# Alternating the key bank in the first steps, a reordered prologue, and a rebuilt tail in a fused perceiver layer

### What is the reference?

```python
x = x + xattn(layernorm(x), ctx_1024)        # 16 heads of 16, 12544 keys, softmax
x = x + linear_attn(layernorm(x))            # feature map max(x,0)+min-exp, gated
# third layer, on z = layernorm(x), no weight:
def rmsnorm(x, w):
    rms = jnp.sqrt(jnp.mean(x * x, axis=-1, keepdims=True) + EPS)
    return w * (x / rms)
def moe_ffn(x, router_w, w1, w2, w3):
    probs = jax.nn.softmax(xt @ router_w, axis=-1)
    topv, topi = jax.lax.top_k(probs, TOPK)
    topv = topv / jnp.sum(topv, axis=-1, keepdims=True)
    ...
    ye = jnp.einsum('eti,eih->eth', jax.nn.silu(h1) * h3, w2)
    out = jnp.einsum('te,eth->th', combine, ye)
h = z + attention(rmsnorm(z, attn_norm_w), wq, wk, wv, wo, freqs_cis)   # causal, rope
x = x + h + moe_ffn(rmsnorm(h, ffn_norm_w), router_w, w1, w2, w3)
```

### What does the change do?

- Keys 4 and 6 are projected into bank 6, the others still into bank 0. The projection of keys 4 to 7 waits for VectorE to have read the keys two before, not one. The 12 unread matmuls of each early step are removed.
- In the prologue the context copy of step 1 and the wv split come before the copies of keys 0, values 0 are projected before keys 1, and the first two maxima groups before values 2.
- In the third layer the scale of layer norm and RMS norm together is one inverse root of `var * (1 + EPS_RMS) + EPS_LN * EPS_RMS`; the layer norm's own root and `xl` are computed later, while the causal probabilities are turned.
- The product with the values puts queries on partitions directly (17 columns for each head), so the copy `oT` and four transposes are removed; three of the four copies of `pT` are now on VectorE.
- The high parts of the first two experts are computed ahead of the causal softmax on ScalarE, and GpSimd's low parts begin once `kbd` is done.
- The router compares logits instead of probabilities, normalises once, and the residual add to `hres` is moved behind the first expert's gate. More `keep_busy` matmuls stand in four places.

```diff
@@ -78,6 +78,10 @@
+def other_key_bank(n):
+    return n % 2 == 0 and LEAD <= n < LEAD + LAG - 1
 def score_banks(k):
@@ -236,6 +239,9 @@
         turn_bank = [B[2], B[3], B[1]]
+        def key_bank(n):
+            return B[6] if other_key_bank(n) else B[0]
@@ -379,6 +385,7 @@
+            pool.wait_ge(S["dve_c_kbd"], 2 * DC)
             for e in range(2):
@@ -454,18 +461,18 @@
             act.activation(ident_r[:, :], ident, ACT.Copy).then_inc(S["act_ident"], 1)
-            keys_high(0)
             context_high(1)
...
             act.activation(wv[:, 0, :, :], w["xv"][:, :, :], ACT.Copy).then_inc(S["act_wkvh"], 1)
+            keys_high(0)
             first_keys_half()
+            values_out(0)
+            context_high(2)
             keys_high(1)
...
                            ).then_inc(S["act_q0"], 1)
-            values_out(0)
-            context_high(2)
             values_out(1)
@@ -494,6 +501,16 @@
+            def highs(e, i):
+                for which in range(2):
+                    for c in range(DC):
+                        last = act.activation(high13[:, i, which, c, :], w13[which][:, e, c, :], ACT.Copy)
+                    last.then_inc(S["act_m_high"], 1)
+            act.wait_ge(S["experts_loaded"], 1)
+            highs(0, 0)
+            highs(1, 1)
             act.wait_ge(S["pe_c_qkT"], 2)
@@ -503,23 +520,12 @@
                 last.then_inc(S["act_c_exp"], 1)
-            for g in (1, 3):
-                act.wait_ge(S["pe_c_pT"], g + 1)
-                act.activation(pT[:, GH * g:GH * (g + 1), :],
-                               B[g][:, :].rearrange("p (h q) -> p h q", q=P), ACT.Copy).then_inc(S["act_c_pT"], 1)
-            def highs(e, i):
-                for which in range(2):
-                    for c in range(DC):
-                        last = act.activation(high13[:, i, which, c, :], w13[which][:, e, c, :], ACT.Copy)
-                    last.then_inc(S["act_m_high"], 1)
-            act.wait_ge(S["experts_loaded"], 1)
-            highs(0, 0)
-            highs(1, 1)
+            act.wait_ge(S["pe_c_pT"], GROUPS)
+            act.activation(pT[:, GH * (GROUPS - 1):H, :], B[GROUPS - 1][:, :].rearrange("p (h q) -> p h q", q=P), ACT.Copy
+                           ).then_inc(S["act_c_pT"], 1)
             act.wait_ge(S["dve_m_sub"], 1)
-            act.activation(small[:, 8:16], small[:, 8:16], ACT.Exp).then_inc(S["act_m_exp"], 1)
+            act.activation(small[:, 8:16], small[:, 192:200], ACT.Exp).then_inc(S["act_m_exp"], 1)
@@ -616,12 +622,12 @@
                 if not swapped and i == 0:
-                    pe.wait_ge(S["kl_ready"], n)
+                    pe.wait_ge(S["kl_ready"], n - 1 if LEAD < n < LEAD + LAG else n)
                 if swapped and i == 0:
...
                     keys_placed(n - LEAD + 1)
-                last = pe.matmul(k_bank[:, cols], wk[rows, pw, c, t * P:(t + 1) * P], cparts[n % 2][rows, pc, c, :],
+                last = pe.matmul(key_bank(n)[:, cols], wk[rows, pw, c, t * P:(t + 1) * P], cparts[n % 2][rows, pc, c, :],
                                  start=not swapped and i == 0, stop=swapped and i % 6 == 5, skip_group_check=True)
@@ -707,12 +713,6 @@
                 max_product(n, 2 * m + 1, 1)
-            def fill(n):
-                for _ in range(n):
-                    pe.matmul(sc_bank[2][:, 0:SK], ident_r[top, :], qM[top, 0:2, :], start=True, stop=True)
@@ -804,6 +804,10 @@
             project(xnT, ["xq"], B[5]).then_inc(S["pe_q"], 1)
+            pe.wait_ge(S["dve_wkvl"], 2)
+            for j in range(2):
+                for half in range(2):
+                    values(0, j, half)
             for t in range(2):
@@ -815,28 +819,30 @@
                 last.then_inc(S["pe_qT"], 1)
-            pe.wait_ge(S["dve_wkvl"], 2)
-            for n in range(2):
-                for j in range(2):
-                    for half in range(2):
-                        values(n, j, half)
+            for j in range(2):
+                for half in range(2):
+                    values(1, j, half)
             for t in range(2):
...
             pe.wait_ge(S["act_q0"], 1)
+            early_maxima(0, 0)
+            early_maxima(0, 1)
             for j in range(2):
...
                 if t < LAG:
-                    early_maxima(t, 0)
-                    early_maxima(t, 1)
+                    if t:
+                        early_maxima(t, 0)
+                        early_maxima(t, 1)
+                    else:
+                        pe.wait_ge(S["cl_ready"], LEAD + 1)
                     for b in range(NB - 1):
...
                             turn_max(b)
-                    fill(12)
                     project_both(t + LEAD, False, 0, 5)
@@ -958,7 +964,7 @@
             project(xnT, ["fv"], B[2]).then_inc(S["pe_c_proj"], 1)
-            keep_busy(6)
+            keep_busy(8)
             pe.wait_ge(S["dve_c_qk"], 1)
@@ -974,21 +980,29 @@
                               start=True, stop=True).then_inc(S["pe_c_scores"], 1)
+            keep_busy(6, B[3])
+            def causal_values(g):
+                if g < GROUPS - 1:
+                    pe.wait_ge(S["dve_c_pT"], g + 1)
+                else:
+                    pe.wait_ge(S["act_c_pT"], 1)
+                for h in range(GH * g, GH * (g + 1)):
+                    last = pe.matmul(B[5][:, 2 * HD * h:2 * HD * h + VW], pT[:, h, :], vaug[:, h, :], start=True, stop=True)
+                return last
             for g in range(GROUPS):
...
                 last.then_inc(S["pe_c_pT"], 1)
-            pe.wait_ge(S["dve_c_pT"], 2)
-            pe.wait_ge(S["act_c_pT"], 2)
-            for g in range(GROUPS):
-                for r in range(GH):
-                    last = pe.matmul(B[4][32 * r:32 * r + VW, g * P:(g + 1) * P], vaug[:, GH * g + r, :],
-                                     pT[:, GH * g + r, :], start=True, stop=True)
-            last.then_inc(S["pe_c_pv"], 1)
-            pe.wait_ge(S["dve_c_oT"], 1)
-            for g in range(GROUPS):
-                last = pe.transpose(B[5][:, g * P:(g + 1) * P], oT[:, g, :], ident)
+                if g < 2:
+                    keep_busy(3, B[3])
+                elif g == 2:
+                    causal_values(0)
+            for g in range(1, GROUPS):
+                last = causal_values(g)
             last.then_inc(S["pe_c_o"], 1)
@@ -1051,6 +1065,7 @@
             up(0, 1, 0)
+            keep_busy(10)
             turn(0, 0)
@@ -1173,6 +1188,9 @@
             turned(xnT, B[4], "pe_xnT", "dve_xnT")
+            dve.wait_ge(S["act_wkvh"], 2)
+            dve.tensor_tensor(wv[:, 1, :, :], w["xv"][:, :, :], wv[:, 0, :, :].bitcast(F32), ALU.subtract
+                              ).then_inc(S["dve_wkvl"], 1)
             keys_low(0)
@@ -1186,9 +1204,6 @@
                                      ALU.mult, ALU.subtract).then_inc(S["dve_qparts"], 1)
-            dve.wait_ge(S["act_wkvh"], 2)
-            dve.tensor_tensor(wv[:, 1, :, :], w["xv"][:, :, :], wv[:, 0, :, :].bitcast(F32), ALU.subtract
-                              ).then_inc(S["dve_wkvl"], 1)
             dve.wait_ge(S["pe_qT"], 1)
@@ -1291,17 +1306,13 @@
                                      ).then_inc(S["dve_c_xn"], 1)
-            variance()
-            root_guess(ln_var, ln_root)
+            dve.tensor_scalar(rms_half, var, -0.5 * (1.0 + EPS_RMS), -0.5 * EPS_LN * EPS_RMS, ALU.mult, ALU.add)
+            link(dve.tensor_scalar(rms_var, var, 1.0 + EPS_RMS, EPS_LN * EPS_RMS, ALU.mult, ALU.add))
+            root_guess(rms_var, c_scale)
             turned(xnT, B[0], "pe_c_xnT", "dve_c_xnT")
-            root_steps(ln_half, ln_root, ln_tmp)
-            link(dve.tensor_scalar(square, ln_root, ln_root, var, ALU.mult, ALU.mult))
-            dve.tensor_scalar(rms_half, square, EPS_RMS, -0.5, ALU.add, ALU.mult)
-            link(dve.tensor_scalar(rms_var, square, EPS_RMS, None, ALU.add))
-            root_guess(rms_var, rms_root)
-            root_steps(rms_half, rms_root, rms_tmp)
-            link(dve.tensor_scalar(c_scale, rms_root, ln_root, None, ALU.mult))
+            root_steps(rms_half, c_scale, rms_tmp)
             dve.memset(vaug[:, :, HD:VW], 1.0)
@@ -1318,7 +1329,6 @@
             dve.tensor_scalar(vaug[:, :, 0:HD], B[2][:, 0:D].rearrange("p (h d) -> p h d", d=HD), c_scale, None, ALU.mult)
-            dve.tensor_scalar(xl[:, :], x2[:, :], mean, ln_root, ALU.subtract, ALU.mult)
             dve.wait_ge(S["pe_c_qkT"], 1)
@@ -1347,12 +1357,16 @@
                 minus_max(g)
-            for g in (0, 2):
+            for g in range(GROUPS - 1):
                 dve.wait_ge(S["pe_c_pT"], g + 1)
...
                                 B[g][:, :].rearrange("p (h q) -> p h q", q=P)).then_inc(S["dve_c_pT"], 1)
-            dve.wait_ge(S["pe_c_pv"], 1)
-            dve.tensor_copy(oT[:, :, :], B[4][:, :].rearrange("p (g q) -> p g q", q=P)).then_inc(S["dve_c_oT"], 1)
+            variance()
+            root_guess(ln_var, ln_root)
```

(35 more changed lines are left out.)

### What did one profiled run look like?

The page is one execution under the profiler, slowest core; times in us unless marked ns, Lnnn a source line. Parts: engine busy times, 40 slices in busy tenths (PEclk is TensorE's granted clock), DMA queues, the critical chain, the costliest instruction groups (busy, mean ns, idle before and its releaser), DMA issues.

```text
span 533.4 us, 19592 instructions
## 1 busy us (share of the span) xinstructions
PE 504.4 (95%) x8408; PEld 459.6 (86%) x8408; DVE 386.6 (72%) x712; ACT 346.4 (65%) x688; POOL 90.0 (17%) x75
## 2 busy tenths in 40 slices
PE   7898999999999999999999999999989989775997
PEld 7888899999999999999999999999877878564886
DVE  5488877777877777787787877787774347938574
ACT  3422687787778878878788787877766720162663
POOL 6761101111111110110110111110000000052000
PEclk9999999999999999999999999999999999869899
DMA  6554544343344434434434344432380079900000
GB/s 200 163 170 150 162 146 140 121 141 125 123 156 148 133 126 138 148 117 160 132 127 144 119 150 137 147 107 91 132 279 4 3 250 377 320 1 1 2 0 10
DMA packets 44630, 70.65 MB, mean 132 GB/s; under 512 B 6784, under 2 KB 15104, under 8 KB 44416
## 3 DMA queue, kind: packets, MB, share of 16 engines
q1 hardware_dynamic: 44304, 69.02, 39.0%
q10 hardware_dynamic: 240, 0.39, 0.3%
HBM read 30.53 MB, written 0.13 MB: 57 GB/s over the span
## 4 chain that ended last, share of the span: by engine, by line
PE 86%; DVE 9%; ACT 2%; issue 1%; POOL 0%; DMA 0%; SPq 0%; DVEq 0%; ACTq 0%
PE weighted L763 17%; PE scores L746 15%; PE bank L642 13%; PE bank L624 13%; PE maxima L669 11%; PE scores L1043 3%; PE maxima L1027 2%; DVE stepmax L1140 2%; PE scores L771 2%; PE bank L1027 2%; PE scores L792 1%; PE bank L571 1%; DVE stepmax L1132 1%; PE bank L591 1%; PE scores L1036 1%
## 5 line engine op out<-in xcount | busy, mean ns | idle before, releaser
L1140 DVE TENSOR_REDUCE stepmax<-maxima 128x2 f32<-128x512 f32 x344 | 225.5, 688 | 73.6 <-PE maxima L669 68.8
L437 ACT ACTIVATE probs<-scores 128x512 f32<-128x512 f32 x376 | 204.1, 596 | 74.1 <-PE scores L746 73.5
L624 PE MATMUL bank<-cparts,wk 64*128 64x256 f32 x1104 | 176.7, 287 | 1.7 <-DVE kst L1123 1.7
L642 PE MATMUL bank<-wv,cparts 64*128 64x256 f32 x1104 | 171.0, 287 | 0.4
L624 PEld LDWEIGHTS bank<-cparts,wk 64*128 64x128 f32 x1104 | 145.5, 187 | 2.6 <-DVE kst L1123 2.6
L642 PEld LDWEIGHTS bank<-wv,cparts 64*128 64x128 f32 x1104 | 145.5, 186 | 1.5 <-PE bank L642 1.5
L746 PE MATMUL scores<-qmat,kT 64*128 64x128 f32 x1504 | 112.9, 265 | 1.3 <-DMA qmat<-maxT 0.6
L669 PE MATMUL maxima<-kT,qM 64*128 64x256 f32 x688 | 111.6, 305 | 1.5 <-DVE stepmax L1140 1.3
L351 POOL TENSOR_TENSOR cparts<-ctxT,cparts 128x512 fp32r<-128x512 f32 x49 | 62.9, 1283 | 285.2 <-ACT cparts L397 285.2
L746 PEld LDWEIGHTS scores<-qmat,kT 64*128 64x128 f32 x1504 | 103.4, 188 | 3.8 <-ACT probs L437 1.7
L763 PE MATMUL weighted<-probs,val 128*17 128x128 f32 x3136 | 96.5, 273 | 0.0
(11 more groups left out here) (224 smaller groups left out, 424.9 us busy)
## 6 DMA issues: line engine op xcount, KB each, us to landing
kT<-kst SPq DMA_DIRECT2D x291, 128.0 KB, 2.6
ctxT<-in_ctxT SPq DMA_DIRECT2D x49, 256.0 KB, 3.2
w<-in_w SPq DMA_DIRECT2D x24, 512.0 KB, 10.1
bias<-in_biases SPq DMA_DIRECT2D x1, 1024.0 KB, 7.4
kT<-kst ACTq DMA_DIRECT2D x3, 128.0 KB, 3.2
qmat<-maxT SPq DMA_DIRECT2D x24, 8.0 KB
w_xk<-in_w_xk SPq DMA_DIRECT2D x1, 256.0 KB, 3.0
w_xq<-in_w_xq SPq DMA_DIRECT2D x1, 256.0 KB, 3.6
```

Of the source, the lines that this page charges most:

```text
L437: act.activation(probs[k % PROBS][:, :, :], late_bank[score_banks(k - q % 2)[q % 2]][:, :].rearrange("p (h q) -> p h q", q=P), ACT.Exp).th ...
L624: last = pe.matmul(k_bank[:, cols], wk[rows, pw, c, t * P:(t + 1) * P], cparts[n % 2][rows, pc, c, :], start=not swapped and i == 0, stop= ...
L642: last = pe.matmul(v_bank[:, cols], cparts[n % 2][rows, pc, c, j * P:(j + 1) * P], wv[rows, pw, c, :], start=not swapped and i == 0, stop= ...
L1140: dve.tensor_reduce(heads[:, 2 * m:2 * m + 2], bank[:, :].rearrange("p (i k) -> p i k", i=2), AX_X, ALU.max).then_inc(S["mx_read"], 1)
```

### How long did it take before?

| | |
|---|---|
| median of 3 runs | 535.7 us (535.12 to 536.69) |
| the profiled execution | 535.16 us, span 533.4 us |
| PE busy | 504.4 us, 95% |
| DVE busy | 386.6 us, 72% |
| ACT busy | 346.4 us, 65% |
| POOL busy | 90.0 us, 17% |
| chain that ended last | PE 86%, DVE 9%, ACT 2% |

### Faster or slower?

New time over old: 0.9899, so faster.

The changed kernel took 529.84 us (median of 17 runs, 528.04 to 534.41) against 535.46 us (17 runs) of the kernel before: the ratio is 0.9899, with a 95% interval of 0.9879 to 0.9919. It is 5.6 us faster where 17.2 were forecast. The profiled span went from 533.4 to 529.6 us. The profiled execution of the changed kernel took 531.45 us at a mean granted TensorE clock of 0.987, so it is one of the longer ones: seven of the 17 ran at 0.994 and took 528.0 to 528.9 us.

What follows compares the result with a forecast made beforehand. TensorE was taken to bound the full steps, dependencies the two ends. Prologue 4.7, early steps 2 and tail 11 us sum to 17.7, so 518.0 us, put at 518.5 for partial overlaps, 8 in 10 between 514.5 and 523.5.

Steps and rivals of the forecast that it cites:

- the tail: End of the kernel, from the causal layer through router and experts: its shorter steps were to give 11 us in all.
- the prologue: Start of the kernel: context copied sooner and values 0 filling the wait start the first early projection near 20.0, 4.7 us earlier.
- the stall: Before the causal softmax: ScalarE, splitting expert weights, waits for their load and stalls the chain by 10 us; slower overall 0.03.
- the 1.46 us multiplication at `hres`: Tail, at 480.76: it overlaps GpSimd's low parts while siblings take 0.43, so moving these gives 1 us.
- The causal product: Tail: without a copy and four transposes, with 17-column products, the attention output comes 3 us sooner.
- The clock in the tail: Shorter idle stretches and filler win 1.5 us at the products at 493.09 and 2 us in the causal part.
- The rotary products: Tail: the fused root frees these products, which started at 457.07, about 2.2 us sooner, once the fq/fk projection ends.
- the router: Tail, ahead of the experts: it was to lose about 1.4 us of its time.
- The early steps: Steps after the prologue: two key banks and removed filler shorten each from 6.30 to some 5.8 us, 2 us in all.
- The feared loss of the clock: Five early steps: without filler the granted clock falls to half, 14 us more; slower overall 0.03.

### Why was the prediction wrong?

The direction was right, and the size was three times too large: 17.2 us forecast, 5.6 measured (535.46 to 529.84). The main cause is that the tail, which was to give 11 us, gave 2.3: with only the change's prologue order and key banks and the old tail the kernel took 532.14 us, with all of the change 529.84. The tail's shorter steps are real, but moving the expert weights' split (into high parts on ScalarE and low parts on GpSimd) ahead of the causal softmax set two new waits into the same chain. With both taken away, by an early signal for the first expert pair and by holding GpSimd's subtractions back until the causal maxima are done, the kernel took 523.21 us, 8.9 us under the kernel with the old tail. The other failing step is the prologue, which was to give 4.7 us and gave 0.8 to 1.8 in the traces.

- **ScalarE's split ahead of the causal softmax.** The prediction named the stall as the way to end slower, gave it 10 us, and left it out of the sum. It happened. ScalarE waits for `experts_loaded`, which the sync engine gives only after issuing the loads of all four pairs, at 457.29 us; the split then holds ScalarE for 4.27 us, the queries are copied at 461.50 instead of about 457, and TensorE stands idle for 4.7 us and restarts at half clock. With ScalarE waiting for the first pair's own counter instead, the split began at 439.72, the first causal masking came 5.2 us sooner, counted from the end of the full steps, and the kernel took 527.4 us. What failed is that I took the wait to be on the load and did not follow in the code when the signal is given. The load itself was in time.
- **GpSimd's subtractions.** The prediction counted 1 us for getting them off the 1.46 us multiplication at `hres`, and nothing for where they went. The gain came (0.42 us there), and the cost was new: beside them one of VectorE's four 128x4 scalings took 1.32 us instead of 0.16 in the changed kernel, and three took 0.77, 1.29 and 0.60 once the signal was early. Holding the subtractions back took 4.2 us off (527.4 to 523.21), of which the trace shows 2.05 as VectorE's own time and the rest mostly as TensorE at 2.4 GHz instead of 1.2. The Trainium skill (SBUF — State Buffer, Who interferes with whom) describes VectorE and GpSimd as sharing a pair of SBUF ports, which an instruction in a two-port mode holds for its whole length; it names `tensor_scalar` among those that can enter such a mode, and says that a VectorE instruction with two inputs in the SBUF contends with a GpSimd one that reads there. The trace agrees: the stretched operations are of these two kinds, and none grew by more than the length of one subtraction (1.26 to 1.46 us). VectorE's subtraction for `wv` in the prologue, 0.69 us before and 1.13 after with GpSimd's split of the context beside it, is another.
- **The causal product, 3 us.** Mis-sized. This is the product with the values in its new form, without a copy and four transposes. I priced it by the steps removed (a copy of 0.70 and transposes of 1.12 us) and not by the weight loads added: 24 matmuls of 17 columns took 3.06 us in the changed kernel, where all 32 of the old form took 1.91. Putting the old form back into the kernel with the early signal moved the time by 0.8 us (527.4 to 526.56), and not upward. The clock weighs more than the form: from the end of the last copy of the probabilities to the normalisation it took 4.03 us with the new form and 3.18 with the old one at a granted clock of 0.50, and 2.01 with the new form at 1.00.
- **The clock in the tail, 3.5 us.** I took the shorter idle stretches to keep it up throughout. At the expert loop it stayed up: the first gated products took 1.40 us instead of 2.38 and those behind them 1.73 instead of 2.35, 1.6 us where 1.5 were forecast. In the causal part it fell to 0.50 all the same in five of the six traces with the new order of the tail: in the changed kernel for some 3 us at 462 us, behind the stall, and again at 476, where the kernel before had it for 3 us at 460 and for 10 us from 469.6. Most of what the changed tail gave is this. At a mean granted clock of 0.981 the changed kernel took 531.88 and 532.83 us and the one with the old tail 532.81 to 533.29; the medians differ by 2.3 us because the changed kernel's runs had a higher clock (median 0.990 against 0.984).
- **The rotary products, 2.2 us, and the router, 1.4 us.** The first was right: they start at 453.39 instead of 457.07, 2.2 us of it beyond the shift of everything before; the late signal took it back behind them. The router from `hres` to the first gate took 8.57 us instead of 10.54; of this 1.97 us about 1.0 is the freed multiplication, so the router gave 0.9. Its end is now set by ScalarE, whose table load of 1.28 us for the sigmoid used to run beside VectorE's work.
- **The prologue, 4.7 us.** This step failed. I laid the work out as if its inputs were there, because ScalarE copied the context of step 1 and `wv` back to back in the trace before, at 10.55 and 11.07. That hid when they had landed. In the changed kernel ScalarE waits for both, until 10.57 and 11.28, and the first early projection came at 23.89 instead of 24.68 (and at 22.85 to 23.57 in five other traces of the same order), not at the 20.0 forecast. From the start of the first product with `wv`, at 12.60 to 13.15, to that projection lie 10.2 to 10.7 us in all six. For 20.0 this product would have had to start before 9.8, sooner than either input had landed. Holding back two later context loads let `wv` land at 10.51 and the projection start at 22.67, so the landing explains only a part of the miss, and the rest lies in the 10.2 us of work behind the product, for which the forecast gave no times.
- **The early steps, 2 us.** Right in mechanism and size: 5.88 us a step instead of 6.30, with VectorE busy for 5.40 of it, which gives 2.05 us from the first projection to the first full step. The feared loss of the clock without the unread matmuls did not come in these steps, where it stayed at 1.00: putting 8 of them back into each step took 532.71 us, 2.9 us more, with steps of 6.26. The prologue and the early steps together gave 3.3 us (535.46 to 532.14), against 6.7 forecast.

What stays open: in the changed kernel's trace the clock fell to 0.50 near 56 us for about 3 us and cost some 1.4 us, and from 15 to 18 us and cost some 0.5, and it did so in no other trace with the same work there. The cause isn't known. By the mean granted clock of each run some 2 of the 4.2 us of holding GpSimd back are VectorE's time and the rest is a higher clock, an estimate from four and six runs. Whether the shorter waits are what kept the clock up is not shown, as each kernel has one trace.

### What carries over to other kernels?

When work is moved ahead of a chain on an engine in that chain, follow each of its semaphores to the instruction that gives it, not to the data that it stands for: a signal queued behind four batches of loads comes when the last is issued. An operation that starts back to back with its predecessor tells nothing of when its input arrived, so a plan to start it sooner needs the landing time of the load, and the length of the work between it and the goal. And work moved off one operation lands on others: look at what runs where it goes, by operand place and engine.

### What did the runs show of the hardware?

VectorE operations of four elements a partition, SBUF to SBUF, took up to 1.32 us beside GpSimd's subtractions, while its 128x1 ones stayed at 0.14 to 0.27 us, as without them, and those with an input in PSUM at their usual length (the masking 0.68). The granted clock differed between executions of the same instructions: 0.50 and 1.00 from 56 to 58 us. Weight loads took longer at the lower clock: a matmul of 17 columns with 128 columns of weights took 0.20 us at 0.50 and 0.115 at 1.00. And the issue of loads was no short matter with many under way: the 24 loads of 512 KB held the sync engine's queue from 428.03 to 457.24 us, up to 3.51 us for one.
